# A graph-transformer layer on one core: normed rows recomputed on ScalarE, the mixer result's steps spread over the pass, slot one-hots split

**Profiler page.** The page is one execution under the profiler, slowest core; times in us unless marked ns, Lnnn a source line. Parts: engine busy times, 40 slices in busy tenths (PEclk is TensorE's granted clock), DMA queues, the critical chain, the costliest instruction groups (busy, mean ns, idle before and its releaser), DMA issues.

```text
span 3061.4 us, 70113 instructions
## 1 busy us (share of the span) xinstructions
PE 2476.2 (81%) x17568; PEld 1982.5 (65%) x17569; DVE 2252.9 (74%) x6888; ACT 1406.1 (46%) x4026; POOL 2024.3 (66%) x2045
## 2 busy tenths in 40 slices
PE   6678888888898998989888998889986476899920
PEld 4556666666677776777777777777764355799910
DVE  6577777777787877788777877777776776677733
ACT  3433333335454454545445454454543443688821
POOL 1377777777777777777777777777676477333356
PEclk8798888889999999999999999999997578999965
DMA  8644444444444444444444444444443121566644
GB/s 209 204 127 128 124 127 145 125 113 115 130 120 120 127 119 124 120 125 122 122 121 119 125 122 124 120 120 124 115 122 105 54 68 34 158 189 190 187 129 144
DMA packets 242385, 391.32 MB, mean 128 GB/s; under 512 B 51379, under 2 KB 180055, under 8 KB 242203
## 3 DMA queue, kind: packets, MB, share of 16 engines
q0 software_dynamic: 92832, 257.12, 31.0%
q1 hardware_dynamic: 136271, 119.53, 13.0%
q10 hardware_dynamic: 13100, 12.90, 1.4%
HBM read 336.71 MB, written 52.67 MB: 127 GB/s over the span
## 4 chain that ended last, share of the span: by engine, by line
PE 36%; DVE 24%; issue 20%; POOL 6%; ACT 5%; DVEq 4%; DMA 3%; ACTq 1%; POOLq 0%; SPq 0%
PE bank L1818 10%; PE bank L2044 5%; DVE G L1244 5%; POOL G L668 5%; PE bank L2061 3%; DVE S L1204 3%; PE bank L1912 2%; DVE acc L1217 2%; PE bank L1843 2%; PE bank L2007 2%; ACT L808 2%; DVEq L1217 2%; POOL zy L731 2%; DMA G<-feat_d,idx 2%; PE bank L1775 1%
## 5 line engine op out<-in xcount | busy, mean ns | idle before, releaser
L668 POOL DMA_INDIRECT G<-feat_d,idx x1712 | 1642.5, 959 | 588.4 <-issue 493.9
L1818 PE MATMUL bank<-G,S 128*125 128x260 f32 x3424 | 955.7, 425 | 137.7 <-DVE acc L1217 131.2
L1818 PEld LDWEIGHTS bank<-G,S 128*125 128x125 f32 x3424 | 666.8, 206 | 277.4 <-DVE acc L1217 157.0
L796 ACT ACTIVATE ST<-bank 125x512 bf16<-125x512 bf16 x428 | 255.6, 597 | 999.1 <-PE bank L1775 979.2
L1244 DVE TENSOR_TENSOR G<-G,bank 128x1024 f32<-128x1024 f32 x428 | 520.0, 1215 | 146.5 <-ACT bank L808 127.3
L1217 DVE TENSOR_TENSOR acc<-bank,acc 125x260 f32 x858 | 365.6, 426 | 221.4 <-issue 142.1
L1204 DVE TENSOR_SCALAR S<-iota,dstt 128x125 bf16<-128x125 f32 x1712 | 392.8, 306 | 3.6 <-issue 1.6
L1788 PEld LDWEIGHTS bank<-nodep,ST 125*128 125x128 bf16 x5136 | 213.7, 97 | 106.5 <-issue 40.8
L800 ACT ACTIVATE S<-S 128x500 f32<-128x500 bf16 x428 | 259.2, 606 | 0.3 <-issue 0.2
L1788 PE MATMUL bank<-nodep,ST 125*128 x5136 | 227.7, 168 | 12.2 <-issue 11.0
L713 POOL DMA_INDIRECT rt<-f_d,pidx x108 | 109.8, 1017 | 189.5 <-DVE pidx L1626 169.6
(11 more groups left out here) (271 smaller groups left out, 3994.5 us busy)
## 6 DMA issues: line engine op xcount, KB each, us to landing
wr<-in_L_ffn_expert_w SPq DMA_DIRECT2D x108, 256.0 KB, 2.9
G<-feat_d,idx POOLq DMA_INDIRECT x1712
y_d<-yo SPq DMA_DIRECT2D x54, 256.0 KB
xm<-xT_d SPq DMA_DIRECT2D x100, 125.0 KB, 3.5
xT_d<-xT ACTq DMA_DIRECT2D x10, 625.0 KB, 5.5
feat_d<-fe ACTq DMA_DIRECT2D x10, 568.8 KB
xin<-in_x SPq DMA_DIRECT2D x10, 560.0 KB
xn_d<-xn SPq DMA_DIRECT2D x10, 560.0 KB
```

The lines of the kernel that those rows point to most:

```text
L668: pool.indirect_dma_start(G[:, j, :], None, feat_d, bass.IndirectOffsetOnAxis(ap=idx[:, j:j + 1], axis=0)).then_inc(s_g[bt], 16)
L796: act.activation(ST[0:P, par, :], turned[0:P, 0:BATCH * TE], ACT.Copy).then_inc(s_ste, 1)
L1818: done = pe.matmul(bank[2 + q][0:P, 0:ROW], S[:, bt, j, :], G[:, bt * BATCH + j, :], start=(u == 0), stop=(u == PAIR - 1))
```

**Old kernel.**

| | before |
|---|---|
| measured time, median of 3 runs | 3063.62 us (3062.76 to 3066.68) |
| profiled execution: its own time / span | 3063.16 / 3061.4 us |
| TensorE busy | 2476.2 us (81%) |
| VectorE busy | 2252.9 us (74%) |
| ScalarE busy | 1406.1 us (46%) |
| GpSimd busy | 2024.3 us (66%) |
| HBM read / written | 336.71 / 52.67 MB |
| chain that ended last, by engine | PE 36%, DVE 24%, issue 20%, POOL 6%, ACT 5% |

**Task.**

```python
xn = _layernorm(x, axis=-1)                      # (x - mean) / sqrt(var + 1e-5)
x = x + gnn(xn, ..., src, dst) + mix(xn[None])[0]
x = x + ffn(_layernorm(x))                       # router, top 2 of 6 experts, three layers each

def gnn(h, ...):                                 # h = xn
    feat = (h @ W).reshape(N, H, D)
    e = leaky_relu(el[src] + er[dst])
    alpha = softmax of e over the edges of each dst
    rst = segment_sum(feat[src] * alpha[..., None], dst, N) + bias
    return h + elu(rst)                          # h is added here

def mix(x, ...):                                 # x = xn
    out = linear_attention(x) @ Wo + bo
    x = layernorm(x + out) * ln1_g + ln1_b       # and xn is added here
    ff = relu(x @ W1 + b1) @ W2 + b2
    return layernorm(x + ff) * ln2_g + ln2_b
```

**Change tried.** The normed rows are no longer stored to DRAM or loaded from it. The first stage keeps, per row, the reciprocal of the deviation and minus the mean times that reciprocal (norm); norm1 is the same with 1.0 added to the scale and -1.0 to the bias. In the mixer, SyncE loads rows of x alone, and ScalarE makes the residual rows (xr) and x + xn - 1 (xa) from them with one instruction each per pass. VectorE's instruction for x + xn - 1 goes. The three instructions left of the mixer result, which all stood after batch 4 of the pass, now stand after batches 2, 4 and 5. In the routing stage, the ten slot one-hots of a group, which were made together late in the next group, are made in three portions of 4, 2 and 4.

```diff
...
     feat_d = nc.dram_tensor("feat_d", (N, ROW), fp32, kind="Internal").ap()
-    xn_d = nc.dram_tensor("xn_d", (N, D), fp32, kind="Internal").ap()
     xT_d = nc.dram_tensor("xT_d", (NT * 128, 2 * P), fp32, kind="Internal").ap()
...
         rows = sb("rows", [128, 9, D])
         BK, BV, BO, B2, G1, E1, G2, E2, GB = range(9)
+        norm = sb("norm", [P, NT, 2])
+        norm1 = sb("norm1", [P, NT, 2])
         rb2r = sb("rb2r", [128, NE])
...
         vb = sb("vb", [P, 2, 2, 128 + 1], fp32, mixer)
         xm = sb("xm", [128, 2, 2 * P], fp32, mixer)
-        xr = sb("xr", [P, D], fp32, mixer)
+        xr = sb("xr", [P, 2, D], fp32, mixer)
         qb = sb("qb", [128, 2, P], fp32, mixer)
...
         s_sd = sem("s_sd")
         s_xn = sem("s_xn")
-        s_xns = [sem(f"s_xns{i}") for i in range(2)]
+        s_xq = sem("s_xq")
+        s_xk = sem("s_xk")
         s_ach = sem("s_ach")
...
             load_x(0, 1)
-            def store_normed(i, v):
-                r = i * 2 + v
-                sp.wait_ge(s_xn, (r + 1) * AU)
-                rows_dma(sp, blocks_of(xn_d, r, P), xn[:, v, :, :], s_xns[v])
-
             for i in range(TABLE_ROUNDS // 2):
                 for v in range(2):
                     load_x(i + 1, v)
-                    store_normed(i, v)
...
                 for v in range(2):
                     load_x(i + 1, v)
-                    store_normed(i, v)
-            for v in range(2):
-                store_normed(AR // 2 - 1, v)
...
             for v in range(2):
                 sp.wait_ge(s_xts[v], 16 * (AR // 2))
-                sp.wait_ge(s_xns[v], 32 * (AR // 2))
+                sp.wait_ge(s_xt[v], AU * (AR // 2))
             sp.wait_ge(s_nt, 1)
...
             def load_xr(m):
-                past(sp, s_res, m)
-                rows_dma(sp, xr[:, :], xn_d[ds(m * P, P), :], s_xr)
+                past(sp, s_xq, m)
+                rows_dma(sp, xr[:, 0, :], x[ds(m * P, P), :], s_xr)
...
             def load_sums(m):
-                past(sp, s_o, m)
-                for c, of in enumerate((x, xn_d)):
-                    rows_dma(sp, xa[:, c, :], of[ds(m * P, P), :], s_xs)
+                past(sp, s_xk, m)
+                rows_dma(sp, xa[:, 0, :], x[ds(m * P, P), :], s_xs)
...
             act.wait_ge(s_rs, 1)
+            def residual_rows(m):
+                act.wait_ge(s_xr, (m + 1) * 32)
+                past(act, s_res, m)
+                act.activation(xr[:, 1, :], xr[:, 0, :], ACT.Identity, bias=norm[:, ds(m, 1), 1],
+                               scale=norm[:, ds(m, 1), 0]).then_inc(s_xq, 1)
+
+            def summed_rows(m):
+                act.wait_ge(s_xs, (m + 1) * 32)
+                past(act, s_o, m)
+                act.activation(xa[:, 1, :], xa[:, 0, :], ACT.Identity, bias=norm1[:, ds(m, 1), 1],
+                               scale=norm1[:, ds(m, 1), 0]).then_inc(s_xk, 1)
+
             def queries_in(m):
...
                         queries_in(i)
                     if 1 in blocks:
+                        residual_rows(i - 1)
                         attention_T(i - 1)
                     edges(*mixer_batch(triple, half, 1))
+                    if 3 in blocks:
+                        summed_rows(i - 3)
                     if 0 in blocks:
...
                 dve.wait_ge(s_sd, r + 1)
                 ch(dve.reciprocal(rstd[:, 1, :], rstd[:, 0, :]))
-                dve.wait_ge(s_xns[v], i * 32)
+                dve.tensor_copy(norm[:, ds(r * AU, AU), 0], rstd[:, 1, :])
+                dve.scalar_tensor_tensor(out=norm[:, ds(r * AU, AU), 1], in0=mv[:, :, 0], scalar=-1.0,
+                                         in1=rstd[:, 1, :], op0=ALU.mult, op1=ALU.mult)
                 dve.wait_ge(s_xt[v], i * AU)
...
                 one_hots(n, n)
             for v in range(2):
-                dve.wait_ge(s_xns[v], 32 * (AR // 2))
+                dve.wait_ge(s_xt[v], AU * (AR // 2))
             dve.memset(vb[:, :, :, 128:129], 1.0)
...
             dve.wait_ge(s_wload, 16 * WLOADS)
+            dve.tensor_scalar(norm1[:, :, 0], norm[:, :, 0], 1.0, None, ALU.add)
+            dve.tensor_scalar(norm1[:, :, 1], norm[:, :, 1], -1.0, None, ALU.add)
             dve.memset(zs[:, :], 1.0).then_inc(s_rs, 1)
...
             def first_residual(m):
                 dve.wait_ge(s_po, m + 1)
-                dve.wait_ge(s_xr, (m + 1) * 32)
-                dve.tensor_tensor(res[:, 0, :], bank[5][0:P, 0:D], xr[:, :], ALU.add).then_inc(s_res, 1)
+                dve.wait_ge(s_xq, m + 1)
+                dve.tensor_tensor(res[:, 0, :], bank[5][0:P, 0:D], xr[:, 1, :], ALU.add).then_inc(s_res, 1)
                 moments(0, m, 16, s_mv1)
...
                                          in1=rows[0:P, E1, :], op0=ALU.mult, op1=ALU.add).then_inc(s_y, 1)
+            def result_centred(m):
+                dve.wait_ge(s_mv2, m + 1)
+                och.start(m * 2)
+                och.issue(dve.scalar_tensor_tensor(out=res[:, 1, :], in0=res[:, 1, :], scalar=zs[:, 18:19],
+                                                   in1=rows[0:P, G2, :], op0=ALU.subtract, op1=ALU.mult))
+
+            def result_scaled(m):
+                past(dve, s_os, m * 32)
+                och.start(m * 2)
+                och.n = 1
+                och.wait()
+                och.issue(dve.scalar_tensor_tensor(out=ob[:, :], in0=res[:, 1, :], scalar=zs[:, 23:24],
+                                                   in1=rows[0:P, E2, :], op0=ALU.mult, op1=ALU.add))
+
             def result(m):
-                past(dve, s_os, m * 32)
-                dve.wait_ge(s_xs, 64 * (m + 1))
-                och.start(m * 3)
-                och.issue(dve.scalar_tensor_tensor(out=res[:, 1, :], in0=res[:, 1, :], scalar=zs[:, 18:19],
-                                             in1=rows[0:P, G2, :], op0=ALU.subtract, op1=ALU.mult))
-                och(dve.scalar_tensor_tensor(out=xa[:, 0, :], in0=xa[:, 0, :], scalar=-1.0, in1=xa[:, 1, :],
-                                             op0=ALU.add, op1=ALU.add))
-                och(dve.scalar_tensor_tensor(out=ob[:, :], in0=res[:, 1, :], scalar=zs[:, 23:24],
-                                             in1=rows[0:P, E2, :], op0=ALU.mult, op1=ALU.add))
-                dve.tensor_tensor(ob[:, :], ob[:, :], xa[:, 0, :], ALU.add).then_inc(s_o, 1)
+                och.start(m * 2)
+                och.n = 2
+                och.wait()
+                dve.wait_ge(s_xk, m + 1)
+                dve.tensor_tensor(ob[:, :], ob[:, :], xa[:, 1, :], ALU.add).then_inc(s_o, 1)
...
                     if 0 in blocks:
                         queries_phi(i)
+                    if 3 in blocks:
+                        result_centred(i - 3)
                     edges(*mixer_batch(triple, half, 3))
...
                         attention(i)
                     if 3 in blocks:
+                        result_scaled(i - 3)
+                    edges(*mixer_batch(triple, half, 5), ends=half == 1)
+                    if 3 in blocks:
                         result(i - 3)
-                    edges(*mixer_batch(triple, half, 5), ends=half == 1)
                     if 2 in blocks:
...
                                          in1=posf[:, :, :], op0=ALU.mult, op1=ALU.add).then_inc(q_pos, 1)
-            def one_hot_slots(g):
+            def one_hot_slots(g, blocks):
                 v = g % 2
                 dve.wait_ge(q_pos, 2 * g + 2)
-                for u in range(AU):
+                for u in blocks:
                     for r in range(2):
...
                 if g + 1 < AR:
                     rows_in(g + 1)
+                if g:
+                    one_hot_slots(g - 1, range(0, 2))
+                if g + 1 < AR:
                     rows_sum(g + 1)
+                if g:
+                    one_hot_slots(g - 1, range(2, 3))
                 logits_low(g)
...
                 routing_weights(g)
                 if g:
-                    one_hot_slots(g - 1)
+                    one_hot_slots(g - 1, range(3, AU))
                 positions(g)
-            one_hot_slots(AR - 1)
+            one_hot_slots(AR - 1, range(AU))
```

**After the run.** Run time went down by 0.88%.

The changed kernel takes 3038.07 us, the median of 4 runs (3036.52 to 3039.22), against 3065.15 us for the kernel before in the same comparison. The ratio is 0.9912, with a 95% interval of 0.9895 to 0.9929: 27 us faster, where 34 were forecast.

What follows compares the result with a forecast made beforehand. No one engine bounds the mixer beside the edges: a chain of waits runs through TensorE in hidden-layer batches, VectorE in mixer-result batches. 3063.6 - 21 - 9 - 4 = 3029.6 us; predicted 3030, range 3006 to 3058.

Steps and rivals of the forecast that it cites:

- The last addition moves for nothing: Mixer: the result's last addition moves from batch 4 to batch 5 within VectorE's part of the chain, gaining nothing.
- The instruction taken off VectorE, 21 us: Mixer: x + xn - 1 leaves VectorE's part of the chain, 0.42 us a pass times 50 blocks, 21 us saved.
- The centring moved beside TensorE's hidden layer, 9 us: Mixer: centring, 0.47 us on the chain, moves to batch 2; VectorE nearly full there, so 9 of possible 24 us saved.
- ScalarE's two instructions are hidden: Mixer: ScalarE's two new instructions, 589 ns each, 59 us in all, hide nearly fully; ScalarE is 46% busy.
- The case that they delay the message product by their full 59 us: Mixer rival: both new ScalarE instructions delay the message product fully, adding 59 us, near 3089 us; chance of slower 0.10.
- The first stage without its stores, 4 us: First stage: 6.4 MB of stores go, x loads no longer queue behind them, two tiny VectorE instructions come; 4 us less.
- Routing stays: Routing stage: the 20.9 us period runs through TensorE's list products; slots made earlier fill VectorE's idle time, no change.

**Why the time was forecast right, and its terms were not.**

**The main cause.** All parts of the change but one wait together shorten the mixer by 60 us, and that wait gives 48 of them back at the jump of VectorE's loop. With this single wait removed from the changed kernel, the one of the second residual for the result's last addition, the mixer went from 1533.0 to 1485.3 us and the kernel from 3038.1 to 2995.7 us (ratios to the kernel before 0.9912 and 0.976). That addition now stands behind batch 5, right ahead of the second residual and the jump. The sequencer must see the addition's end, and so the end of the 1.2 us message product in front of it, before it can issue the residual and jump. The jump comes 1.79 us after the product's start in the mean, where it came beside it (-0.06 us) in the kernel before. From a taken jump to the next iteration's first instruction VectorE needs 4.1 to 5.4 us in the mean, and only what was issued before the jump can run in that time. From the product's start to the next iteration it is 6.51 us with the wait and 4.53 without: 1.98 us, of which 1.41 are the later jump and 0.57 a longer way behind it. Times 22 taken jumps that is 44 of the 48 us.

That it is the wait at the jump, and not the wait as such, the two kinds of pass show: without it the passes that end in the jump fell from 33.67 to 31.11 us, and the passes that have the wait but no jump did not get shorter (29.21 to 29.58 us).

TensorE's clock has a share in the 48 us that no run isolated. In the changed kernel TensorE's longest idle time beside a jump was 4.0 us in the mean. Its granted clock fell to the lower level of 1.2 GHz 24 times in the mixer, for 113 us in all, and 22 of these falls came 3 to 6 us after a jump, behind such idle time. Without the wait it idled 2.0 us there, and the clock was low 19 times, for 72 us in all. TensorE was busy for 1351.9 us of the mixer in the one and 1337.7 in the other.

The traces also show what lies between a taken jump and the next instruction. The jump itself is recorded with 0.06 us, and at the jump of 1637.13 us of the changed kernel the sequencer's next instruction starts 3.12 us later. The queue that carries instructions (q14; the trace does not say for which engine) moves a packet of 8 KB in between. These are its rows in the view of transfers, for the kernel before (1656.1 to 1660.6 us), the changed one (1637.2 to 1640.3) and the one without the wait (1616.5 to 1619.3):

```profile
q14 instruction: 2, 0.02, 0.9%
```

```profile
q14 instruction: 1, 0.01, 1.4%
```

```profile
q14 instruction: 1, 0.01, 1.1%
```

It is so at each of the 22 taken jumps: two packets in the kernel before and its two variants, one in the changed kernel and its seven. In all eleven traces the sequencer's next instruction starts 1.8 to 2.2 us after the last of these packets starts. What differs is when that packet starts: 2.37 us after the jump in the kernel before, 1.68 in the changed one, 1.11 without the wait. At the last iteration, where no jump is taken, the next instruction comes 1.0 to 1.6 us after the branch. "A taken branch whose target isn't in the current 2-page window forces a DMA fetch of the target page before execution can continue", says the Trainium skill in Runtime: NRT & Kernel Launch, Instruction fetch mechanics; these packets agree with it, though no run removed the fetch.

The Trainium skill's Advanced Engine Details and Errata, Engine Queue Depths, gives VectorE a queue of 8 instructions on trn2. No run here shows its depth. The trace agrees that the sequencer runs ahead, as without the wait it jumped at 1616.5 us with two additions still to start at 1617.22 and 1617.56.

**"The last addition moves for nothing": wrong.** This is the step that failed. Its 0.42 us were counted and moved within VectorE's part, but not what stood behind it. With the addition alone put back after batch 4 the kernel took 3006.9 us and the mixer 1494.2, against 3038.1 and 1533.0: the move that was priced at nothing cost 39 us of mixer.

**The instruction taken off VectorE, 21 us: too small.** It was counted at its own 0.42 us a pass. Left out of the kernel before, with nothing else changed, it gave 0.60 us a pass, 30 us of mixer (1545.6 to 1515.6), and a ratio of 0.9892. The same shape added after batch 4 of the changed kernel, with nobody waiting for it alone, cost nothing (1531.7 against 1533.0). In its own place it was a link in a chain in which each instruction of the result waited for the end of the one before; that this made the difference is argued and not isolated.

**The centring moved beside TensorE's hidden layer, 9 us: not settled.** With the last addition after batch 4 in both kernels, it gave 5 us (1499.3 to 1494.2), which is no more than two traces with the same mixer differed by.

**ScalarE's two instructions are hidden: right.** They take 0.59 us each as forecast, and leaving them out changed the mixer from 1533.0 to 1535.0 us. The case that they delay the message product by their full 59 us did not come.

**The first stage without its stores, 4 us: right in kind.** The first message product starts 12.2 us earlier in the two traces compared, but the kernels with these stores start it at 130.1 to 139.6 us and those without at 126.8 to 131.4, 5.8 us apart in the mean.

**Routing stays: right.** From the last second residual to the end of the routing tables it is 318.2 us for 319.4.

The mixer's steps, each from one trace of a kernel:

| from the kernel before | mixer, us | step |
|---|---|---|
| kernel before | 1545.6 | |
| VectorE's x + xn - 1 instruction left out | 1515.6 | -30.0 |
| changed kernel with the result together after batch 4 | 1499.3 | -16.3 |
| centring moved to batch 2 | 1494.2 | -5.1 |
| last addition moved behind batch 5, without the wait | 1485.3 | -8.9 |
| the wait of the second residual for it: the changed kernel | 1533.0 | +47.7 |

That the forecast of 3030 us came within 8 us is in part luck. In the mixer 30 us too little were counted for all that makes it shorter, and nothing for the wait at the jump, which costs 48: together 12.6 us where 30 were forecast. Ahead of the mixer the two traces differ by 13.2 us where 4 were forecast, and part of that is scatter of the first stage. Behind it they differ by 0.8 us the other way.

The step of -16.3 holds the rows made by ScalarE and the fewer loads, and it lies at the jump: from the product's start to the next iteration it is 5.39 us ahead of the step and 4.60 behind it, 0.79 us, times 22 some 17 us. Leaving out the loads of normed rows for the sum gave 5 us of mixer and did not shorten the way from the jump (5.34 us). That way is 5.3 to 5.4 us in the three kernels with two instruction packets behind the jump and 4.1 to 4.9 in the eight with one. The code of the loop has another length in the two groups; that its place in the fetched blocks makes the second packet is a guess, and no run tested it.

**What to carry to other kernels.**

Look at the last instructions ahead of a loop's jump as at a place of their own. As this kernel has it, what stands there should wait for nothing recent, the engine's own work above all, so that the sequencer jumps while long instructions still run; here one wait on the engine's own addition cost 42 us in 23 iterations. And price an instruction by leaving it out where it stands: here its duration was 21 us and its place 30 us of mixer, and in another place it cost nothing that the traces show.

**What the runs showed that was not expected.**

- A taken jump of VectorE's loop of two passes costs 4.1 to 5.4 us in the mean from the jump to the first instruction of the next iteration, against 0.06 us recorded for the jump and 1.0 to 1.6 us where the loop ends and no jump is taken. TensorE then waits for VectorE: 3.56 us in the changed kernel at this place, as its timeline shows.

```profile
1637.98 0.39 PE L1804 MATMUL bank<-ident,S 128*125 128x128 bf16 x4
1641.93 1.47 PE L1847 MATMUL bank<-G,S 128*125 128x260 f32 x4 [3.56 <-DVE acc L1226]
```

- The first stage with the same stores ended in single traces 9.5 us apart (the first message product at 130.1 and 139.6 us), with the granted clock of 20 to 120 us at 0.91 and 0.83, so its gain cannot be read from one pair of traces.
